# Four layers joined by one schedule: samples and pairs of neighbouring layers share loop bodies, group norm split in two, and a shifted order in the fourth layer

## The diff under test

The two attention layers become one row of 32 bodies (`attention_layers`). The body for L0's last samples does the products of L1's first ones, as it does those of its own next samples elsewhere; the old drain and fill between L0 and L1 are gone. A norm is split on DVE into a part ahead of PE's matmul and a part behind it (`dve_norm_in`, `dve_norm_out`), put at different places of a body, and takes 7 steps in place of 8; POOL's addition of epsilon is folded into DVE's last step. L1's last body takes up layer 2's first padding and depthwise taps, and PE's taps of pair 0 stand between L1's last turns. Layer 2's last pairs take up the first two normalised pairs of layer 3 and its first spike. In layer 3's loop ACT normalises pair i+3 between the turn and the second count (before: behind the third count), and DVE makes the spike of pair i+3 ahead of its second clip (before: that of pair i+2 at the head of the body). The loops of layer 2 are unrolled.

```diff
+        def attention_layers(eng, body):
+            def one(i, norm=None):
+                body(eng, *(sample_of(i + d) for d in (0, -1, -2, 1, 2)), norm)
+            def loop(L, first, end):
+                with eng.Fori(0, (end - first) // 2) as i:
+                    for par in range(2):
+                        at = Sample(i + first // 2, par)
+                        body(eng, *((L, moved(at, d)) for d in (0, -1, -2, 1, 2)), None)
+            one(0)
+            one(1, (0, 1))
+            loop(L0, 2, B - 4)
+            one(B - 4, (1, 0))
+            for i in range(B - 3, B + 2):
+                one(i)
+            one(B + 2, (1, 1))
+            one(B + 3)
+            loop(L1, 4, B - 4)
+            one(2 * B - 4, (2, 0))
+            for i in range(2 * B - 3, 2 * B):
+                one(i)
+        def pe_last(pe):
+            pe_values(pe, L1, B - 1, 1)
+            pe_turn(pe, L1, B - 1, 0)
+            pe_taps(pe, 0, 0)
+            pe_out(pe, L1, B - 2)
+            pe_turn(pe, L1, B - 1, 1)
+            pe_pointwise(pe, 0, 0)
+            pe_out(pe, L1, B - 1)
+        def act_last(act):
+            act_heads(act, L1, B - 1, 0)
+            act_out(act, L1, B - 2)
+            act_heads(act, L1, B - 1, 1)
+            act_l2_out(act, 0, 0)
+            act_out(act, L1, B - 1)
+        def dve_last(dve):
+            dve_heads(dve, L1, B - 1, 1)
+            dve_depthwise(dve, 1, 1)
+            for s in (B - 2, B - 1):
+                dve_new_x(dve, L1, s)
...
         def pe_sample(pe, cur, prev, prev2, nxt, nxt2, norm):
...
             pe_transpose(pe, L, s, 2)
+            if norm:
+                pe_mix_norm(pe, *norm, prev2 or (L, -1))
...
         def dve_sample(dve, cur, prev, prev2, nxt, nxt2, norm):
...
+            else:
+                dve_depthwise(dve, 0, 0, 0, 2)
             if L.wide:
                 dve_heads(dve, L, s, 0)
+            if not nxt:
+                dve_depthwise(dve, 0, 0, 2, 4)
+            if norm:
+                dve_norm_out(dve, *norm)
...
+        def act_l2(act):
+            for j in range(PAIRS):
+                if j:
+                    act_l2_out(act, j, j % 2)
+                if j + 2 < PAIRS:
+                    act_pad(act, j + 2, j % 2)
+                    act_first_tap(act, j + 2, j % 2)
+                if j == PAIRS - 2:
+                    act_l3(act, -3)
+                    act_l3_norm(act, 1, 1)
+        def dve_l2(dve):
+            dve_norm_in(dve, 2, 1)
+            for j in range(2, PAIRS):
+                dve_depthwise(dve, j, j % 2)
+                if j == 2:
+                    dve_norm_out(dve, 2, 1)
+                if j == 6:
+                    dve_norm_out(dve, 3, 0)
+                if j == 7:
+                    dve_l3_spike(dve, 0, 0)
+                dve_l2_stats(dve, j - 2)
+                if j == 5:
+                    dve_norm_in(dve, 3, 0)
+            dve_l2_stats(dve, PAIRS - 2)
...
-                for at in pair3(i + 1):
-                    act_l3_turn(act, *at)
-                for at in pair3(i + 2):
-                    act_l3_count(act, *at, 1, 3)
+        def act_l3(act, i):
...
+            for at in pair3(i + 1):
+                act_l3_turn(act, *at)
+            if i != -2:
                 for at in pair3(i + 3):
                     act_l3_norm(act, *at)
+            for at in pair3(i + 2):
+                act_l3_count(act, *at, 1, 3)
-        def dve_l3(dve):
-            for i in range(L3_FIRST, L3_LAST):
-                for at in pair3(i + 2):
-                    dve_l3_spike(dve, *at)
...
+        def dve_l3(dve, i):
...
+            for at in pair3(i + 1):
+                dve_l3_kv(dve, *at)
+            for at in pair3(i + 3):
+                dve_l3_spike(dve, *at)
+            for at in pair3(i + 2):
+                dve_l3_clip(dve, *at, 1, 3)
+            if i == -1:
+                dve_l2_stats(dve, PAIRS - 1)
+                dve_norm_in(dve, 3, 1)
+            if i == 0:
+                dve_norm_out(dve, 3, 1)
```

More of the change, by code:

```diff
@@ L276, in build @@
         gn_pe = sem("gn_pe")
-        gn_eps = sem("gn_eps")
         gn_done = sem("gn_done")
@@ L676, in shift, with first_of @@
                 return Sample(self.pair + (self.parity + n) // 2, (self.parity + n) % 2)
+        def first_of(L, s):
+            return L.wide and isinstance(s, int) and s == 0
         def moved(s, n):
@@ L710, in pe_qkv @@
                 wait(pe, evac_sem(L, par, i), evac_before(L, s, par, b) + before)
+                if first_of(L, s) and i < 2:
+                    pe.wait_ge((L0.s.evac_a, L0.s.evac_b)[b], evac_before(L0, B, 0, b))
                 o = ps_qkv[b]
@@ L766, in pe_values @@
                 wait(pe, L.s.divided, pair_count(s, j - 1))
+                if first_of(L, s) and j == 0:
+                    pe.wait_ge(L0.s.divided, B)
             elif j == 0:
@@ L799, in pe_turn @@
             wait(pe, L.s.heads_sb, heads_before(L, s, j, 1))
+            if first_of(L, s) and j == 0:
+                pe.wait_ge(L0.s.heads_sb, B)
             if j == 1:
                 wait(pe, L.s.y_ready, s * 1)
-            pe_mix_normed(pe, L, s, B - 3)
+                if first_of(L, s):
+                    pe.wait_ge(L0.s.y_ready, B)
             rows = 128 if L.wide else C
@@ L809, in pe_out @@
         def pe_out(pe, L, s):
-            turned = moved(s, 1) if L.wide and not (isinstance(s, int) and s == B - 1) else s
+            last_of = isinstance(s, int) and s == B - 1
+            turned = moved(s, 1) if L.wide and not last_of else s
             pe.wait_ge(L.s.heads_sb, head_count(L, turned, 1 if turned is s else 0))
+            if last_of and not L.wide:
+                pe.wait_ge(L1.s.heads_sb, head_count(L1, 0, 0))
             wait(pe, L.s.y_ready, s * 1)
-            pe_mix_normed(pe, L, s, B - 4)
             o = ps_mix[0:C, 0:T]
@@ L821, in pe_out, with pe_mix_norm @@
             last.then_inc(L.s.out_ready, 1)
+        def pe_mix_norm(pe, layer, half, read):
+            L, s = read
+            wait(pe, L.s.y_ready, s + 1)
+            pe_group_norm(pe, layer, half)
         def act_norm(act, L, s):
-            act.wait_ge(gn_done, 2 * gn_count(L.n, 0))
+            gn_ready(act, L.n, 0 if isinstance(s, int) and s < HB else 1)
             if isinstance(s, int) and s < 2 and L.n:
@@ L986, in pool_residual, with pe_sample @@
                     nc.gpsimd.tensor_tensor(new, straight, old, ALU.add).then_inc(L.s.residual, 1)
-        def pair_at(s, j):
-            return moved(s, j // 2), j % 2
-        def pe_sample(pe, L, s, prev, nxt, nxt2):
+        def pe_sample(pe, cur, prev, prev2, nxt, nxt2, norm):
+            L, s = cur
             pe_scores(pe, L, s, 1)
             if prev:
-                pe_values(pe, L, moved(s, -1), 1)
+                pe_values(pe, *prev, 1)
             if nxt:
-                pe_qkv(pe, L, moved(s, 1), L.v_index(0), L.v_index(0) + 1)
-            if prev and L.wide:
-                pe_turn(pe, L, moved(s, -1), 0)
+                v = nxt[0].v_index(0)
+                pe_qkv(pe, *nxt, v, v + 1)
+            if prev and prev[0].wide:
+                pe_turn(pe, *prev, 0)
@@ L1001, in pe_sample @@
             pe_transpose(pe, L, s, 0)
-            if nxt and L.wide:
-                pe_qkv(pe, L, moved(s, 1), L.v_index(0) + 1, L.v_index(1))
+            if nxt and nxt[0].wide:
+                pe_qkv(pe, *nxt, v + 1, L1.v_index(1))
             pe_transpose(pe, L, s, 1)
-            if prev == 2:
-                pe_out(pe, L, moved(s, -2))
+            if prev2:
+                pe_out(pe, *prev2)
             if nxt:
-                pe_scores(pe, L, moved(s, 1), 0)
+                pe_scores(pe, *nxt, 0)
@@ L1009, in pe_sample @@
             pe_values(pe, L, s, 0)
-            if nxt and L.wide:
-                pe_qkv(pe, L, moved(s, 1), L.v_index(1), L.v_index(1) + 1)
+            if nxt and nxt[0].wide:
+                pe_qkv(pe, *nxt, L1.v_index(1), L1.v_index(1) + 1)
             pe_transpose(pe, L, s, 2)
+            if norm:
+                pe_mix_norm(pe, *norm, prev2 or (L, -1))
             if nxt2:
-                pe_qkv(pe, L, moved(s, 2), 0, 1)
+                pe_qkv(pe, *nxt2, 0, 1)
             pe_transpose(pe, L, s, 3)
+            if norm:
+                pe_qkv(pe, *nxt2, 1, 2)
+                pe.wait_ge(gn_step, gn_count(*norm) * STEPS)
@@ L1016, in pe_sample, with act_sample @@
             if prev:
[L1017 to L1023, removed]
+                pe_turn(pe, *prev, 1)
+            if nxt2 and not norm:
+                pe_qkv(pe, *nxt2, 1, 2)
+        def act_sample(act, cur, prev, prev2, nxt, nxt2, norm):
+            L, s = cur
+            if prev and prev[0].wide:
+                act_heads(act, *prev, 0)
@@ L1024, in act_sample @@
             act_exp(act, L, s, 0)
-            if nxt and L.wide:
-                evacuate(act, "act", L, moved(s, 1), L.v_index(0) + 1)
+            if nxt and nxt[0].wide:
```

(178 more changed lines are left out.)

222 lines of the change are left out of this document (64 added, 158 removed).

## What the kernel has to compute

```python
# layer 0 (L0): 12-head attention inside 8x8 windows, 8 channels a head
attn = softmax(q * scale @ k.T + bias);  y = (attn @ v) @ proj_w.T + proj_b
# layer 1 (L1): the same on the image rolled by 4, 32 channels a head, two masked windows
y = roll(softmax(q @ k.T * scale + pos_emb + masks) @ v @ w_out + b_out)
# layer 2: 3x3 depthwise convolution, then 1x1 convolution (ternary weights)
y = pointwise(depthwise(x))
# layer 3: spike(x) = round(clip(x, 0, 4)) / 4
q, k, v = (spike(conv_bn(spike(x), w)) for w in (q_w, k_w, v_w))
y = conv_bn(spike(q @ (k.T @ v) * scale), p_w)
```

## Where the time went without the edit

| | |
|---|---|
| time, median of 3 (lowest to highest) | 463.68 us (462.47 to 466.44) |
| the profiled execution's own time; its span | 464.35 us; 462.5 us |
| busy share of PE, DVE, ACT, POOL | 84%, 69%, 53%, 43% |
| chain of waits, share by engine | PE 67%, DVE 17%, issue 5%, ACT 5%, DMA 3% |

### Its profile

One profiled execution on the slowest core, in us unless ns is written; L12 is line 12 of the kernel. 1 busy time (PEld: TensorE's weight loads), 2 busy tenths in 40 slices (PEclk: granted clock), 3 DMA queues, 4 the chain that ended last, 5 costly groups with the idle time before them and its releaser, 6 DMA issues.

```text
span 462.5 us, 13941 instructions
## 1 busy us (share of the span) xinstructions
PE 389.2 (84%) x4971; PEld 283.4 (61%) x4971; DVE 320.8 (69%) x738; ACT 246.5 (53%) x554; POOL 197.8 (43%) x327
## 2 busy tenths in 40 slices
PE   0258689999999887899999999999996989657774
PEld 0258478888888764677777877878774323224331
DVE  0588387787787845767777777777771899545773
ACT  0010457777778555565556666655544534257761
POOL 8102065756766734524444443334452242441231
PEclk9999999999999999999999999999999999768996
DMA  8800000000000000000000000000000000000111
GB/s 281 154 5 1 1 2 4 2 0 0 0 0 0 1 1 1 3 2 3 0 0 0 0 0 0 0 0 0 0 2 2 1 0 0 1 0 17 37 34 52
DMA packets 8511, 7.02 MB, mean 15 GB/s; under 512 B 5058, under 2 KB 8130, under 8 KB 8354
## 3 DMA queue, kind: packets, MB, share of 16 engines
q1 hardware_dynamic: 3984, 5.26, 4.0%
q10 hardware_dynamic: 4498, 1.38, 1.7%
HBM read 5.06 MB, written 1.57 MB: 14 GB/s over the span
## 4 chain that ended last, share of the span: by engine, by line
PE 67%; DVE 17%; issue 5%; ACT 5%; DMA 3%; DVEq 1%; POOL 0%; ACTq 0%
PE bank L748 11%; PE bank L775 11%; PE bank L716 11%; PE bank L757 9%; PE bank L726 6%; DVE conv L1210 5%; PE bank L818 5%; PE bank L1289 3%; PE bank L805 3%; DMA table<-in_L_conv_rpb_table 3%; PE bank L557 2%; PE bank L820 1%; DVE stats L586 1%; DVE row_max L938 1%; ACT kvT L1322 1%
## 5 line engine op out<-in xcount | busy, mean ns | idle before, releaser
L974 POOL TENSOR_TENSOR probs<-probs,row_max 128x384 f32<-128x384 f32 x128 | 105.4, 831 | 124.0 <-DVE row_max L938 123.0
L934 DVE TENSOR_TENSOR probs<-bank,bias 128x384 f32<-128x384 f32 x128 | 65.4, 553 | 56.3 <-PE bank L748 55.7
L839 ACT ACTIVATE probsT<-bank 128x384 f32<-128x384 f32 x128 | 60.9, 492 | 65.7 <-PE bank L757 65.7
L938 DVE TENSOR_REDUCE row_max<-probs 128x6 f32<-128x384 f32 x128 | 68.2, 546 | 0.9
L757 PE MATMUL bank<-cst,probs 128*128 128x128 f32 x384 | 62.3, 280 | 0.0
L748 PE MATMUL bank<-k,q 64*64 64x128 f32 x1536 | 58.0, 282 | 3.9 <-ACT k L884 2.2
L775 PE MATMUL bank<-v,probsT 128*64 128x18 f32 (+1 forms) x1536 | 57.7, 219 | 1.7 <-ACT probsT L839 0.9
L775 PEld LDWEIGHTS bank<-v,probsT 128*64 128x64 f32 x1536 | 50.1, 137 | 13.3 <-issue 11.2
L748 PEld LDWEIGHTS bank<-k,q 64*64 64x64 f32 x1536 | 42.3, 135 | 24.4 <-issue 24.3
L900 DVE COPY v<-bank 64x384 f32<-64x384 f32 (+1 forms) x96 | 46.8, 488 | 11.9 <-PE bank L726 9.7
L716 PE MATMUL bank<-xn,w 128*128 128x256 f32 x192 | 49.6, 382 | 1.4 <-DVE v L900 1.2
(11 more groups left out here) (139 smaller groups left out, 589.7 us busy)
## 6 DMA issues: line engine op xcount, KB each, us to landing
rel_bc<-in_L_conv_rel_index SPq DMA_DIRECT2D x1, 2048.0 KB, 9.9
x<-in_x SPq DMA_DIRECT2D x4, 384.0 KB, 13.1
out_dram<-y_out SPq DMA_DIRECT2D x8, 192.0 KB, 2.1
w<-in_L_conv_w_qkv ACTq DMA_DIRECT2D x1, 432.0 KB, 5.1
cst<-in_consts ACTq DMA_DIRECT2D x1, 421.0 KB
p<-in_L_conv_w_out ACTq DMA_DIRECT2D x1, 144.0 KB, 5.0
pos<-in_L_conv_pos_emb SPq DMA_DIRECT2D x8, 2.0 KB
b_qk<-in_L_conv_qkv_b ACTq DMA_DIRECT2D x8, 0.1 KB, 7.0
```

The lines of the kernel that those rows point to most:

```text
L839: nc.scalar.activation(probsT[w][:, :], ps_probsT[w % 2][:, 0:NP * 128], ACT.Exp).then_inc(L.s.probsT_sb, 1)
L934: nc.vector.tensor_tensor(out, scores, b, ALU.add).then_inc(L.s.biased, 1)
L938: nc.vector.tensor_reduce(row_max[w][:, :], probs[w][:, :, :], AX.X, ALU.max).then_inc(L.s.maxed, 1)
L974: nc.gpsimd.tensor_tensor(probs[w][:, :, :], probs[w][:, :, :], by_row(row_max[w]), ALU.subtract).then_inc(L.s.shifted, 1)
```

## Measured

Run time went down by 5.3%.

The changed kernel takes 439.86 us (median of 4, 439.16 to 440.41) where the kernel before took 464.9 us on the same chip: a ratio of 0.9465, 95% interval 0.9415 to 0.9515. The forecast was 442 us, range 435 to 450.

The account below looks back on a forecast made before the run. PE bounds the attention layers, PE and DVE nearly fill the convolution, and latency through ACT, DVE and PE sets the fourth layer. 6.5 + 0.7 + 5 + 8.5 + 1.2 = 21.9 us, from 463.7 to 441.8; predicted 442, range 435 to 450.

Parts of the forecast that it names:

- The first seam: Between attention layers L0 and L1: joined bodies remove the serial drain and fill and hide the norms, 6.5 us.
- the norm ahead of layer 2: Norm between layer 1 and layer 2, counted with the first seam's joined bodies: 0.7 us.
- The second seam: L1's tail into layer 2's convolution: one pair's PE and DVE work moves into the tail, 5 us.
- The third seam: Layer 2's end into layer 3: early normalising and spike remove PE's 3.12 us wait and the clock stays high, 8.5 us.
- a faster next pair: Start of layer 3, within the third seam's 8.5 us: the next pair also starts faster; no separate size given.
- The clock part: Start of layer 3, within the third seam's 8.5 us: without idling the granted clock, 0.62 there, should stay high.
- The loop order: Layer 3's steady cycle: the earlier spike removes the first product's 0.17 us wait, about 0.2 us a pair, 1.2 us in all.

## Review

### Why the prediction was right, and which sizes were off

The main cause of the outcome: PE had the same 4971 matmuls to do and idled at three seams between layers, where one layer drained before the next filled; the change does the work of both layers there side by side. It also shortens layer 3's cycle, which latency sets, from 5.73 to between 5.06 and 5.16 us. With the two attention layers joined alone the kernel went from 464.57 to 456.21 us (8.4 us). In the changed kernel, putting the seam to layer 2 back cost 4.1 us (443.94 against 439.86), and putting all of layer 3 back, start, loop order and norm, cost 8.7 us (448.54), 8.4 by the spans. These make 21 of the 25 us. Most of the other 4 us may be the spread of the kernel before, whose medians differ by 2.9 us from one set of runs to another: it took 464.9 us beside the changed kernel and 461.99 beside the one with layer 3 put back. Against that 461.99 the joined layers 0 to 2 alone gain 13.4 us, which leaves 11.6 of the 25 us for layer 3 in place of 8.7; the three parts then make 24 us.

- **The first seam.** The forecast took 6.5 us out of 8.6 us of idle PE, and 0.7 us for the norm ahead of layer 2: 7.2 us. Between layer 0's first product and the scores of layer 1's last sample the traces are 7.4 us apart. The mechanism holds: of 6.2 us idle in the 35.9 us around the seam 1.3 us is left. The step from idle time of the bounding engine to gain is good here: DVE, the next busiest, had 22.2 of these 35.9 us.
- **The second seam.** The forecast took one pair of eight, 5 us, and said that PE's taps delay layer 1's last output but are work done early. The stretch shrank by 5.7 us; with the seam put back it grew by 4.9 us, and 4.1 us of that reached the end.
- **The third seam: near in sum, wrong in part.** The forecast took 8.5 us for the early start of layer 3, because the wait goes and because the clock stays high. Its own rows gave 6.7 us (18.2 us for the wait and two pairs, less two steady cycles of 5.73); the other 1.8 us, for a faster next pair, had no row. Between layer 2's last product and the third pair's first it now takes 10.8 us in place of 18.2, 7.5 us less, with the new place of the second norm and the new order in it. The clock part failed. With the start put back late the kernel took 443.60 us. With PE also kept busy in the gap, so that the nine products took 2.14 us and not 3.71, it took 443.16 us. Of the 1.57 us that PE saved, the second pair's first product gained 0.53 us, as ACT counts the products one by one at 0.78 us; 0.2 us was left at the end, the clock having fallen later instead. What the early start gives by itself is 3.7 us. The forecast also had no word of the new wait of 3.24 us at the second norm. With the norm alone put back in its old place the kernel took 439.50 us, within 0.4 us of the changed kernel: the wait only moves ahead of the second pair.
- **The loop order: the mis-sized term.** The forecast read 0.17 us of idle ahead of the first product and took 0.2 us a pair, 1.2 us in all. With the old order put back the kernel took 443.14 us, 3.3 us more, and the cycle 5.76 us where it is 5.06 to 5.16. Two things were missed. The idle is counted from the end of the projection at the full length of its three matmuls, and the next product can start before that end: it came 0.98 us after the projection's start before (433.23 to 434.21) and 0.65 us after it now (416.06 to 416.71), which is 0.33 us. And the kv chain (count, transpose, product of k and v, three DVE steps) that the forecast held fixed also shortened: from the first count to the attention product 3.39 us before (429.37 to 432.76), 3.19 now (412.39 to 415.58), as DVE's last kv step no longer runs beside POOL's addition. The profile shows that addition released by the store of the output, and DVE now starts the output 1.04 us behind the cycle's first product (411.55 to 412.59) where it was 0.34 (428.48 to 428.82). With 0.04 us between product and count this is the whole 0.57 us. How much the spike's place gives alone, and how much the addition's, was not tried. The rows before:

```profile
429.37 0.78 ACT L1298 ACTIVATE count<-bank,bn_b,bn_s 96x512 int32<-96x512 f32 x1 [0.92 <-PE bank L1289]
...
431.74 1.76 POOL L1376 TENSOR_SCALAR y_out<-x,bn_b 96x512 f32<-96x512 f32 x1 [3.96 <-DMA out_dram<-y_out]
...
432.06 0.64 DVE L1341 TENSOR_TENSOR kv_parts<-kv,kv_parts 96x192 bf16<-96x192 f32 x1
...
432.76 0.64 PE L1348 MATMUL bank<-qkv,kv_parts 96*96 96x256 bf16 x4 [0.85 <-DVE kv_parts L1341]
...
433.23 0.81 PE L1366 MATMUL bank<-spike_a,w_parts 128*96 128x512 bf16 x3
```

- **The sum.** Third seam and order together were forecast at 9.7 us and measured 10.75 from layer 2's last product to the end. Two errors, the clock taken too dear and the order too cheap, went against each other, so that this part of the sum came out near is luck. With start and order put back one at a time the losses are 3.5 and 3.0 us of span, and putting the norm back gains 0.9; all three together lose 8.4. The parts cover for each other: with early pairs in hand the second norm can hide in either place, and with none, the waits for spike and norm follow one another (3.11, 2.02 and 1.18 us of idle PE).

What stays open: with layer 3 wholly as before behind the joined layers 0 to 2, it takes 62.3 us from layer 2's last product to the end, against 64.6 us in the trace of the kernel before. The order there is the same but for the norm's one step fewer on DVE and on POOL, and the kernel with only the attention layers joined, which has that shorter norm too, took 64.4 us. So most of the 2.3 us is not the edits' work. It goes with the granted clock: up to the second pair 10.5 us at 0.82 (11.1 at 0.59 in the kernel before), up to the third 6.5 at 0.76 (7.2 at 0.68), and in the last iteration 15.7 at 0.86 (16.7 at 0.76). Why the clock was higher in that run is not known. Open too is why the changed kernel takes 0.6 us more than before between the second sample of layer 1 and its last (151.08 against 150.45 us), and how much of layer 3's shorter cycle each of its two causes gives.

### What to carry to other kernels

Where the bounding engine idles at a border between stages, its idle time there is a good estimate of what joining the stages gives (here 8.6 us idle, 7.4 to 8.4 us gained), provided that the engine behind it is not near its own limit. In a loop set by latency, don't size a reordering by the idle time in front of one instruction: compare start to start along the whole chain, and look at which engine's work will slide to another place beside it. Price a slow clock by what reaches the next stage: where a slower engine takes the results one by one, 1.57 us of it were worth 0.53 us there.

### What was not expected of the hardware

- **POOL beside DVE.** A DVE step on two SBUF inputs (96x192) takes 0.35 us alone and 0.64 to 0.81 us while POOL adds a bias to 96x512; the DVE clip of a count goes from 0.42 to 0.85 us beside the same addition in the changed kernel (`spike_a`), where it is off the path. The Trainium skill, "SBUF — State Buffer", section "SBUF: two separate sides", says that a DVE instruction on two SBUF inputs and a GpSimd instruction that reads SBUF share a port pair as an exclusive lock, and the later one blocks for the whole instruction. The traces agree that such a step is lengthened, but not that it waits to the end: with the loop order put back it ended at 411.28, 0.80 us ahead of POOL's recorded end at 412.08, though spans on POOL are rough. The lengthened clip does look like a wait to the end: in each of four cycles it ended 0.28 us behind POOL's recorded end (417.83 and 417.55 us in one).
- **The clock follows the idling, and can be moved but not kept.** After 2.3 us of idle PE the nine products of layer 3's first pair took 3.71 us, at a granted clock of 0.63 up to the second pair's start; with PE busy in the gap 2.14 us at 1.00, and then the following 8.2 us, up to the third pair and with a wait of 2.8 us in them, went at 0.59, where the kernel without that extra work had 0.88 and a wait of 3.24 us. The Trainium skill, "TensorE: Matmul & The Clock Gate", section "What's actually happening", says that idling is the throttled state and activity releases it; the two runs agree.
